# Weights loaded in 40 pieces with at most four on their way

## What was changed

Each of the 40 pieces gets a load of its own. Load k waits until load k - 4 has landed, so at most four loads of weights are on their way. Four semaphores are used in turn, and ScalarE waits for the piece's own load instead of for that of its slice. The order of the loads, of x among them, and the order on each engine are the same. The filler helper now takes the number of one filler instead of a count; their number and places are the same, and some write the other of their two PSUM banks.

```diff
-LOAD_AT = [col for col in PIECE_AT if col < AT_ROUTED] + list(range(AT_ROUTED, WCOLS, SLICE)) + [WCOLS]
-LOADS = len(LOAD_AT) - 1
+AHEAD = 4
...
-            loaded = [taken_over.enter_context(nc.sbuf_tensor(f"loaded{i}", [P, LOAD_AT[i + 1] - LOAD_AT[i]], F32))
-                      for i in range(LOADS)]
+            loaded = [taken_over.enter_context(nc.sbuf_tensor(f"loaded{k}", [P, PIECE_AT[k + 1] - PIECE_AT[k]], F32))
+                      for k in range(PIECES)]
...
-        load_in = sems("load_in", LOADS)
+        load_in = sems("load_in", AHEAD)
...
             def load(k):
-                sp.dma_start(loaded[k][:], weights[:, LOAD_AT[k]:LOAD_AT[k + 1]]).then_inc(load_in[k], 16)
+
+                if k >= AHEAD:
+                    sp.wait_ge(load_in[k % AHEAD], 16 * (k // AHEAD))
+                sp.dma_start(loaded[k][:], weights[:, piece_cols(k)]).then_inc(load_in[k % AHEAD], 16)
...
-            for k in range(3, LOADS):
+            for k in range(3, PIECES):
                 load(k)
...
             def split_piece(*pieces):
                 for k in pieces:
-                    act.wait_ge(load_in[load_of(k)], 16)
-                    copy(w_hi[:, piece_cols(k)], unsplit(k), ACT.Copy).then_inc(piece_hi, 1)
+                    act.wait_ge(load_in[k % AHEAD], 16 * (k // AHEAD + 1))
+                    copy(w_hi[:, piece_cols(k)], loaded[k][:], ACT.Copy).then_inc(piece_hi, 1)
...
-            def filler(count):
-
-                for n in range(count):
-                    mm(hb[2 * (n % 2)][:, D:], ident[:], ident[:, None, :].broadcast_to([P, 2, P]), start=True, stop=True)
+            def filler(n):
+
+                mm(hb[2 * (n % 2)][:, D:], ident[:], ident[:, None, :].broadcast_to([P, 2, P]), start=True, stop=True)
```

More of the change, by code:

```diff
@@ L174, in piece_cols @@
             return slice(PIECE_AT[k], PIECE_AT[k + 1])
[L176 to L183, removed]
         def wait_split(eng, until):
@@ L478, in split_piece @@
                     pool.wait_ge(piece_hi, k + 1)
-                    tt(w_lo[:, piece_cols(k)], unsplit(k), w_hi[:, piece_cols(k)].bitcast(F32),
+                    tt(w_lo[:, piece_cols(k)], loaded[k][:], w_hi[:, piece_cols(k)].bitcast(F32),
                        ALU.subtract).then_inc(piece_lo_p, 1)
@@ L589, in split_piece @@
                     dve.wait_ge(piece_hi, k + 1)
-                    vec.tensor_tensor(w_lo[:, piece_cols(k)], unsplit(k), w_hi[:, piece_cols(k)].bitcast(F32),
+                    vec.tensor_tensor(w_lo[:, piece_cols(k)], loaded[k][:], w_hi[:, piece_cols(k)].bitcast(F32),
                                       ALU.subtract).then_inc(piece_lo_v, 1)
@@ L1209, in _ @@
             pe.wait_ge(consts, 3)
-            filler(4)
+            filler(0)
+            filler(1)
+            filler(0)
+            filler(1)
             n1_transposed(0)
-            filler(2)
+            filler(0)
+            filler(1)
             qk(0, 0)
             qk(0, 1)
-            filler(1)
+            filler(0)
             n1_transposed(1)
@@ L1218, in _ @@
             dots(0)
-            filler(3)
+            filler(1)
+            filler(0)
+            filler(1)
             n1_transposed(2)
```

## The computation

```python
# _L0_attn_ref, EMBED 256, 16 heads of 16
qkv = (x @ W_qkv).reshape(b, s, 3, 16, 16)
scores = einsum('bshd,bsHd->bshH', q, k) / 4
attn = einsum('bshH,bsHd->bshd', softmax(scores), v).reshape(b, s, 256)
return attn @ W_out + b_out

# _L0_ffn_ref, E = 16 experts of I = 176, shared SH = 352
h1 = einsum('td,eid->tei', xt, W1)
h3 = einsum('td,eid->tei', xt, W3)
g = silu(h1) * h3 * combine[:, :, None]
y = einsum('tei,edi->td', g, W2)
z = silu(xt @ Ws1.T) * (xt @ Ws3.T) @ Ws2.T
return y + z

x = x + _L0_attn_ref(_layernorm(x), ...)
x = x + _L0_ffn_ref(_layernorm(x), ...)
```

## Where the time went without the edit

| | before |
|---|---|
| time, median (3 runs) | 176.39 us (175.71 to 176.65) |
| the profiled execution's own time | 176.81 us |
| its span on the slowest core (core 3) | 174.7 us |
| spans of the 8 cores | 169.9 to 174.7 us |
| PE busy | 158.4 us (91%) |
| DVE, ACT, POOL busy | 95.5, 80.1, 86.8 us |
| HBM read | 11.36 MB |
| splits to `w_hi` on ACT | 40, 24.4 us |
| splits to `w_lo` on POOL | 38, 49.6 us |
| ACT's waits for loads of weights | 3.4 us, 2 times |

### Profiler output for the unedited kernel

How to read it: one execution, slowest core, us unless ns; L and a number is a source line. 1 busy time by engine, 2 the same in 40 slices (tenths; PEclk the granted TensorE clock), 3 DMA queues, 4 the chain that set the end, 5 groups by cost and what they waited for, 6 DMA issues and landing times.

```text
span 174.7 us, 3718 instructions; the slowest of 8 cores (169.9 to 174.7 us)
## 1 busy us (share of the span) xinstructions
PE 158.4 (91%) x1450; PEld 147.4 (84%) x1450; DVE 95.5 (55%) x236; ACT 80.1 (46%) x154; POOL 86.8 (50%) x84
## 2 busy tenths in 40 slices
PE   6869947997799999999999999689989999999983
PEld 5458736785789999999999998479989999999972
DVE  6588872898778573363653457554534333333332
ACT  3362953587179735844257359225522223231230
POOL 5172071399696288899968965010053222222220
PEclk9996996599699999999999999979999999999999
DMA  6899999990000000000000000000000001000001
GB/s 104 235 306 302 342 327 322 325 330 22 0 0 4 0 0 4 2 0 4 0 6 0 0 4 0 0 0 0 4 0 2 4 0 60 4 0 0 0 4 60
DMA packets 3731, 12.12 MB, mean 69 GB/s; under 512 B 385, under 2 KB 1410, under 8 KB 3714
## 3 DMA queue, kind: packets, MB, share of 16 engines
q1 hardware_dynamic: 3714, 11.88, 21.7%
HBM read 11.36 MB, written 0.52 MB: 68 GB/s over the span
## 4 chain that ended last, share of the span: by engine, by line
PE 72%; DVE 7%; ACT 7%; issue 5%; DMA 3%; POOL 3%; SPq 1%; DVEq 0%; POOLq 0%; ACTq 0%
PE hb L1152 32%; PE scores L1194 9%; PE y L1194 9%; PE hb L1005 4%; DMA xs<-x 3%; PE pa L1005 3%; PE scores L1005 3%; PE scores L1077 3%; PE ops L1099 2%; PE hb L1052 2%; POOL g L497 1%; PE pa L1110 1%; ACT g_hi L326 1%; PE scores L1178 1%; ACT work L275 1%
## 5 line engine op out<-in xcount | busy, mean ns | idle before, releaser
L1152 PE MATMUL hb<-xt,w_hi 128*128 128x256 f32 x352 | 56.6, 283 | 0.0
L497 POOL TENSOR_TENSOR g<-g,spread 128x512 f32<-128x512 f32 x22 | 28.4, 1290 | 49.7 <-ACT g L316 34.6
L479 POOL TENSOR_TENSOR w_lo<-loaded,w_hi 128x512 fp32r<-128x512 f32 (+3 forms) x38 | 49.6, 1327 | 1.8 <-ACT w_hi L236 1.7
L1152 PEld LDWEIGHTS hb<-xt,w_hi 128*128 128x128 f32 x352 | 48.1, 189 | 0.1
L1152 PE MATMUL hb<-xt,w_lo 128*128 128x256 f32 x176 | 35.2, 281 | 0.0
L775 DVE TENSOR_TENSOR g_lo<-hb,g_hi 128x512 fp32r<-128x512 f32 (+1 forms) x26 | 17.4, 670 | 29.6 <-ACT g_hi L326 29.5
L316 ACT ACTIVATE g<-hb 128x512 f32<-128x512 f32 (+1 forms) x26 | 15.0, 577 | 30.7 <-PE hb L1152 26.8
L769 DVE TENSOR_TENSOR hb<-hb,g 128x512 f32<-128x512 f32 x22 | 15.4, 699 | 24.7 <-POOL g L497 18.9
L326 ACT ACTIVATE g_hi<-hb 128x512 fp32r<-128x512 f32 (+1 forms) x26 | 15.1, 580 | 27.0 <-DVE hb L769 15.5
L1152 PEld LDWEIGHTS hb<-xt,w_lo 128*128 128x128 f32 x176 | 27.1, 189 | 0.0
L236 ACT ACTIVATE w_hi<-loaded 128x512 fp32r<-128x512 f32 (+3 forms) x40 | 24.4, 638 | 3.5 <-DMA loaded<-weights 3.4
(11 more groups left out here) (123 smaller groups left out, 259.2 us busy)
## 6 DMA issues: line engine op xcount, KB each, us to landing
loaded<-weights SPq DMA_DIRECT2D x11, 768.0 KB, 19.7
loaded<-weights SPq DMA_DIRECT2D x4, 256.0 KB, 5.7
loaded<-weights SPq DMA_DIRECT2D x1, 384.0 KB, 8.7
loaded<-weights SPq DMA_DIRECT2D x1, 368.0 KB, 7.4
loaded<-weights SPq DMA_DIRECT2D x1, 352.0 KB, 7.9
xs<-x SPq DMA_DIRECT2D x2, 128.0 KB, 4.3
xs<-x SPq DMA_DIRECT2D x1, 256.0 KB, 6.3
out<-xs SPq DMA_DIRECT2D x1, 256.0 KB, 2.2
```

The source lines that it names most:

```text
L479: tt(w_lo[:, piece_cols(k)], unsplit(k), w_hi[:, piece_cols(k)].bitcast(F32), ALU.subtract).then_inc(piece_lo_p, 1)
L497: tt(g[:], g[:], spread[UNITS[k][1]][:].rearrange("p q t -> p (q t)"), ALU.mult).then_inc(scaled_done, 1)
L1152: last = mm(bank[:, q * PT:(q + 1) * PT], w[:, first:first + P], xt[p][:, part, k2, :], start=w is w_hi and part == 0 and k2 == 0, stop=w ...
```

## Expected

While weights stream in, the kernel was taken as bound by TensorE's in-order program, not the weights. 176.4 - 0.8 (instruction fetch) - 0.4 (clock) = 175.2 us, 8 in 10 between 172.8 and 176.9.

## On the chip

Faster: a run takes 1.3% less time than it did.

The changed kernel takes 173.97 us (median of 4 runs, 173.59 to 174.69), beside 176.44 us for the kernel before. The ratio is 0.987, with a 95% interval of 0.983 to 0.992: 1.3% faster, 2.5 us.

What follows compares the result with a forecast made beforehand.

Steps and rivals of the forecast that it cites:

- The weights are far ahead of their use, so a slower stream costs nothing: Weight stream: some 15 us of slack through piece 18, so ending at 42 to 47 us instead of about 41 costs nothing.
- The stall of 3.10 us with no releaser is the fetch of TensorE's instructions behind the weights: TensorE at 24.09 us, amid 64 products: its 3.10 us stand was read as instruction fetch sharing DMA engines with the weights.
- The fetch loses 0.5 to 1 us: TensorE's 3.1 us stall: shorter rows and a shallower backlog were to cut it by some 0.5 to 1 us.
- Core 0 has a second such stall, 2.79 us at 13.54 us: Core 0, at 13.54 us: a 2.79 us step was also read as instruction fetch sharing the DMA engines with the weights.
- The clock gives back 0.4 us: Behind the stall, where the granted clock is 0.61 for 8 us: the clock was to return 0.4 us in the sum.
- TensorE, busy from 60 us on, passes the gain on: From 60 us on TensorE is busy 107.76 of 115 us, so the earlier gain was to reach the end.

Runs made afterwards that it cites:

- second profile: The changed kernel as it is, run again on the chip of the 40 unlimited loads with a pause that costs no wait: 174.07 us, ratio 0.989.

## Looking back

### Why the prediction was right, and which steps were off

The forecast was 175.2 us (172.8 to 176.9), with 0.45 for faster by over 0.5%; 173.97 us was measured. The direction and the cause hold; the gain forecast was 1.2 us, and 2.5 us came, as the shorter stall was put too low.

The main cause: TensorE's shorter wait for its own instructions. Where it has issued 213 matrix products, in every core at the 47th of the 64 small products of the second tile's scores, it stood with no releaser for 2.85 us in the mean of the cores; with at most four pieces on their way it stood for 1.14 us (0.90 us in a second profile). In each profile with stalls TensorE went on 1.1 to 1.6 us after the end of a 16 KB packet of the instruction queue. The packet itself took 0.9 to 1.1 us in the mean of the cores in every kernel; what moved is its start, from 0.46 us after the end of the 47th product to 1.42 us before it. With the stream of weights paused there, the stall was gone on all eight cores, and where the pause made nobody wait, the kernel took 171.65 us beside 175.30 us. With the same 40 pieces and no limit it took 175.71 beside 175.48 us, so the limit is the part that works, and the cut into pieces alone gives nothing. By kernel:

```
loads, limit                      GB/s, 20 to 24 us   mean stall, us   packet's start, us   ratio of times
18, none (before)                        323               2.85              +0.46            1
18, none, new fillers                    329               2.28              -0.16          175.36 / 175.48
40, none                                 307               2.44              +0.07            1.002
18, two large ones                       236               1.83              -0.54            0.993
40, four (the change)                    203               1.14              -1.42            0.987
40, four, second profile                 237               0.90              -1.44            0.989
40, none, paused at the stall          4 to 89             0                 -3.09            0.980
18, none, paused at the stall          4 to 58             0                 -3.07            1.011
```

(Rates, stalls and starts are means of the eight cores of one profile; the start is told from the end of the 47th product. In the paused kernels part of the stretch lies behind the pause. The last kernel lost its gain to another wait, told below.)

Point by point:

- *The weights are far ahead of their use, so a slower stream costs nothing.* Right. ScalarE's waits for loads were 3.4 us before and 2.5 us after. The rate was put too high: I took 260 to 320 GB/s and an end at 42 to 47 us, and the trace shows 180 to 264 GB/s and an end at about 52 us. The slack covered that. It has an end: where the pause held back 768 KB loads, the first of them took 6.31 us to land, TensorE stood for 4.18 us, and the kernel was 1.1% slower.
- *The stall of 3.10 us with no releaser is the fetch of TensorE's instructions behind the weights.* Right. That it depends on the traffic of weights is shown by both pauses. That what it waits for is instructions is shown by the trace: the stall comes at the same place of the program in all kernels, and it ends a steady 1.1 to 1.6 us behind a packet of the instruction queue (that the packet is TensorE's own is read from this timing). The page of the profile has 12 packets with 0.20 MB in this queue; each is 16384 bytes. The Trainium skill, in "Runtime: NRT & Kernel Launch" under "Instruction fetch mechanics", has engines refill their instruction memory in blocks of 16 KiB through a DMA queue that the sequencer drives itself, and the size of these packets agrees. It calls the cost of a block boundary mostly hidden; here, with the DMA engines 97 to 102% busy by the trace, 2.85 us of it were not.
- *The fetch loses 0.5 to 1 us.* This is the term that was mis-sized: it lost 1.71 us in the mean of the cores (2.85 to 1.14). By the means of the table the packet started some 3.5 us later than in the paused kernels before the change, and some 1.7 us later after it; with the start in the paused kernels taken as undisturbed, that is an estimate of what the weights cost it. I had reckoned with a stream that stays nearly saturated; the limit took it from 323 to 203 GB/s at that place.
- *Core 0 has a second such stall, 2.79 us at 13.54 us.* Wrong reading. The step stands as "issue" in the chain, but TensorE was busy with products and fillers there. The chain then goes to GpSimd, which waited for a variance that VectorE, in the order of its program, computed at 16.14 us behind a reduction. From the timeline of the kernel before, core 0:

```profile
14.14 1.56 PE L1052 MATMUL hb<-ident 128*128 128x256 f32 x6
...
16.14 0.14 DVE L625 TENSOR_SCALAR var<-mv 128x1 f32<-128x1 f32 x1
...
16.36 0.56 POOL L485 TENSOR_TENSOR rstd<-var,neg_half 128x1 f32<-128x1 f32 x1 [2.82 <-DVE var L625]
```

  The same step is in the changed kernel, not shortened. The chain of waits of its core 3:

```profile
12.51 0.51 POOL rstd L478
13.01 2.90 issue
15.92 0.02 POOLq L484
```

- *The clock gives back 0.4 us.* Right in direction, its size not isolated. On the chip of the second profile the mean granted clock of the cores was 0.970 over seven runs of the kernel before (0.967 to 0.973) and 0.979 over five of the changed kernel (0.975 to 0.983). The mean span of the cores fell from 171.3 to 168.8 us there, by 2.5 us. The stall explains 1.4 to 2.0 us of it, as it went from 2.28 or 2.85 us (the two profiles with the old loads, neither of them taken beside it) to 0.90 us. The other 0.5 to 1.1 us are an estimate of what the clock can have given. In the kernel whose pause made nobody wait, the clock was 1.00 on all cores from 24 to 36 us, but 0.79 in their mean from 36 to 44 us, and over the whole span 0.981, hardly above that of the changed kernel.
- *TensorE, busy from 60 us on, passes the gain on.* Right: the stall lies ahead of a chain that is three quarters TensorE (75% of the span after), and the time fell by 2.5 us where the stall fell by 1.7 us.

What stays open: whether the short rows add something to the limit (the intervals of 0.987, 0.989 and 0.993 overlap, and the limits differ in bytes as well, 1 MB and 1.5 MB), and whether the packet of instructions starts sooner because of the shorter backlog or because of the gaps in which the DMA engines idle. The Trainium skill, "DMA: Bandwidth & Descriptors", section "Queues, rings and completion order", has each DMA engine take its queues in turn, a packet at a time. By that rule alone the limit would matter little as long as the engines are busy, as the fetch would get its turn with a deep backlog too; the runs show 2.44 us without and 1.14 us with the limit at the same rows, with a DMA share of 0.97 to 1.01 and of 0.81 to 0.97 from 20 to 24 us. No run tells the two apart. Nor does the limit work evenly: with two large loads on their way two cores stood for 3.1 us and two for 0.2 and 0.3 us.

### What to carry to other kernels

A stall of one engine with no releaser, at the same instruction on every core and while the DMA engines are full, is worth a test: look for a packet of the instruction queue that ends shortly before the engine goes on, then pause the bulk transfers there and see whether the stall goes. If the bulk has slack, issue it so that the DMA engines have room for the fetch, best as a pause around the place (2.0% here) and more weakly as a limit on what is on its way (1.3%, and 1.1% beside the pause); piece sizes alone did nothing. Check first what the first transfer behind a pause holds up, and check that an "issue" step in the chain is idle time on the engine's own timeline too.

### What the runs showed that I had not expected

- The depth of the queue cost rate at once: with four loads of 256 KB on their way the stream fell from 307 to 203 GB/s from 20 to 24 us (237 in a second profile), though a load still took 4.8 us (median) from issue to landing, beside 10.7 us without a limit.
- Behind the pause a load of 768 KB took 6.31 us to land with others issued right behind it, though nothing was ahead of it.
- The stall comes in steps of about 0.27 us: 0.64, 1.18, 1.44, 1.73, 1.99, 2.25, 2.55, 2.81, 3.09 are most of the values seen, with 0.35, 0.90 and 3.35 in the same row. What steps so is not known.
